# Spare bf16 matmuls on TensorE around the last routing step of a fused attention and expert kernel

## The diff under test

A helper multiplies the first 128 bf16 pieces of the fp32 identity matrix by themselves, n times, into a bank from which the attention's values had been read. The products are not used. It is called at three places of TensorE's instruction stream: 16 times behind the last `fold`, 28 times between the expert counts and the wait for the slot products' inputs, and 60 times behind the slot products. `mm` is the matmul instruction.

```diff
+BUSY = (16, 28, 60)
...
+            def keep_busy(n):
+
+                for _ in range(n):
+                    mm(o_bank[0][:, 0:P], ident[:, :].bitcast(BF16)[:, 0:P], ident[:, :].bitcast(BF16)[:, 0:P], start=True, stop=True)
+
...
                     if step == "fold":
                         fold(c, i)
+                        if c == NCH - 1 and i == TT - 1:
+                            keep_busy(BUSY[0])
...
                         mm(a_bank[1][:, 0:E], onesb[:, :], which, start=(n == 0), stop=(n == TT))
+                    keep_busy(BUSY[1])
                 pe.wait_ge(what_made, c + 1)
...
                 if c == NCH - 1:
                     ins.then_inc(slots_full, 1)
+                    keep_busy(BUSY[2])
```

## The program it belongs to

```python
x = x + xattn(layernorm(x), ctx, mask, Wq, Wkv, Wproj, bproj)      # 16 heads
xf = layernorm(x).reshape(N, D)
probs = softmax(xf @ router_w.T);  chosen_e = argmax(probs)
pos = cumsum(one_hot(chosen_e))[chosen_e] - 1;  kept = pos < C      # C = 384
buf = zeros(E, C, D).at[chosen_e, clip(pos)].add(xf * kept)
h = gelu(buf @ w1 + b1);  eo = h @ w2 + b2                          # F = 1024
x = x + eo[chosen_e, clip(pos)] * (max(probs) * kept)
```

## Where the time went without the edit

| | before |
|---|---|
| time, median of 3 runs | 316.75 us (316.72 to 316.76) |
| time of the profiled execution | 316.55 us |
| span of the profiled execution | 314.8 us |
| mean granted TensorE clock | 0.97 |
| TensorE busy | 281.8 us (90%) |
| VectorE busy | 210.4 us (67%) |
| ScalarE busy | 180.9 us (57%) |
| GpSimd busy | 151.4 us (48%) |
| TensorE's share of the chain that ended last | 77% |

### Profiler output for the unedited kernel

The page is one execution under the profiler, slowest core; times in us unless marked ns, Lnnn a source line. Parts: engine busy times, 40 slices in busy tenths (PEclk is TensorE's granted clock), DMA queues, the critical chain, the costliest instruction groups (busy, mean ns, idle before and its releaser), DMA issues.

```text
span 314.8 us, 5552 instructions
## 1 busy us (share of the span) xinstructions
PE 281.8 (90%) x1846; PEld 198.4 (63%) x1846; DVE 210.4 (67%) x507; ACT 180.9 (57%) x336; POOL 151.4 (48%) x217
## 2 busy tenths in 40 slices
PE   1889799989999999999999912999999999999991
PEld 0636346454463536534443702999999999999991
DVE  2788185557897838877679762678674866373780
ACT  6443944745426634254836433589793979393970
POOL 6689994774014100000010047348989686838182
PEclk9999999999999999999999965799999999999999
DMA  7965179001380056000303666465566666630000
GB/s 244 267 154 128 24 166 300 4 2 46 80 186 0 1 172 168 0 3 17 123 2 134 234 174 213 101 237 176 178 191 222 193 213 162 221 93 19 25 23 13
DMA packets 31764, 38.63 MB, mean 123 GB/s; under 512 B 7107, under 2 KB 25047, under 8 KB 31729
## 3 DMA queue, kind: packets, MB, share of 16 engines
q1 hardware_dynamic: 29425, 33.05, 35.5%
q0 software_dynamic: 2304, 5.14, 5.7%
HBM read 24.93 MB, written 8.03 MB: 105 GB/s over the span
## 4 chain that ended last, share of the span: by engine, by line
PE 77%; DVE 8%; ACT 7%; DMA 3%; issue 2%; POOL 2%; POOLq 0%; ACTq 0%; DVEq 0%
PE bank L1241 15%; PE bank L1259 14%; PE bank L1006 6%; PE bank L1030 5%; PE bank L969 4%; PE bank L1009 4%; PE bank L970 4%; PE bank L1033 4%; PE bank L1107 4%; PE bank L903 3%; PE bank L1013 2%; PE bank L1220 2%; PE bank L893 2%; DMA xg<-rows,tok_load 1%; PE bank L975 1%
## 5 line engine op out<-in xcount | busy, mean ns | idle before, releaser
L1385 ACT ACTIVATE pt<-bank 128x512 f32<-128x512 f32 x80 | 46.5, 597 | 45.3 <-PE bank L1009 35.4
L1625 DVE TENSOR_REDUCE mx<-bank 128x4 f32<-128x512 f32 x64 | 41.8, 683 | 11.7 <-PE bank L970 11.2
L1532 ACT ACTIVATE h<-bank,b1T 128x256 f32<-128x256 f32 (+1 forms) x64 | 34.5, 539 | 23.2 <-PE bank L1241 21.5
L846 POOL TENSOR_TENSOR w_lo<-w_sb,w_hi 128x512 fp32r<-128x512 f32 x26 | 32.8, 1291 | 23.7 <-ACT w_hi L1539 23.7
L1259 PE MATMUL bank<-w_hi,h_hi 128*128 128x256 f32 x136 | 40.5, 298 | 0.2 <-DVE h_lo L1900 0.2
L1259 PE MATMUL bank<-w_hi,h_lo 128*128 128x256 f32 x136 | 38.3, 282 | 0.0
L1259 PE MATMUL bank<-w_lo,h_hi 128*128 128x256 f32 x136 | 38.3, 281 | 0.0
L786 POOL TENSOR_SCALAR var<-xr 128x1 f32<-128x1 f32 (+1 forms) x7 | 1.6, 226 | 73.6 <-DVE xr L1682 57.9
L1009 PE MATMUL bank<-qs,ks_main 128*128 128x512 f32 x64 | 36.2, 580 | 0.0
L970 PE MATMUL bank<-kd_hi,q_hi 128*128 128x512 f32 x64 | 35.0, 583 | 0.0
L1533 ACT ACTIVATE h_hi<-bank,b1T 128x256 fp32r<-128x256 f32 (+1 forms) x64 | 34.6, 540 | 0.0
(11 more groups left out here) (214 smaller groups left out, 620.3 us busy)
## 6 DMA issues: line engine op xcount, KB each, us to landing
w_sb<-in_L_ffn_w_dram SPq DMA_DIRECT2D x16, 1024.0 KB, 5.6
qs<-q_hi SPq DMA_DIRECT2D x32, 128.0 KB, 2.4
xr<-in_x_dram SPq DMA_DIRECT2D x4, 512.0 KB, 5.1
qs<-q_lo SPq DMA_DIRECT2D x16, 128.0 KB, 2.4
out_dram<-xr SPq DMA_DIRECT2D x4, 512.0 KB, 4.0
rows<-xr SPq DMA_DIRECT2D x3, 520.0 KB, 3.4
ks_main<-k_dram SPq DMA_DIRECT2D x12, 64.0 KB, 2.2
wkv_sb<-in_L_xattn_Wkv_dram SPq DMA_DIRECT2D x1, 512.0 KB, 5.1
```

Source lines behind the costliest of these rows:

```text
L846: p.tensor_tensor(w2_lo[e % 2][:, fs, :], w2_sb[e % 2][:, fs, :], w2_hi[e % 2][:, fs, :].bitcast(F32), ALU.subtract).then_inc(w2lo_made, 1)
L1385: a.activation(pt[:, n % UN, :], st_bank[n % 2][:, :], ACT.Exp, scale=SCALE).then_inc(exp_done, 1)
L1532: a.activation(h32[:, f % HB, 0:width], h_bank[f % 4][:, 0:width], ACT.Gelu, bias=b_)
L1625: v.tensor_reduce(mx[:, t, 4 * u:4 * u + 4], scan_bank(c, n)[:, :].rearrange("p (h m) -> p h m", h=4), AX_X, ALU.max).then_inc(scan_read, 1)
```

## Measured

Change in run time: +1.1%.

The changed kernel took 320.5 us in the median of six runs (320.1 to 322.6); the kernel before took 317.04 us in six (the three of the table above and three more). The ratio is 1.0114 with a 95% interval of 1.0094 to 1.0134: slower by about 3.5 us. The forecast was 316.4 us.

What follows compares the result with a forecast made beforehand. VectorE's split of the second weights was taken to pace the first expert, capping a held clock's gain at 1.8 us. With the clock expected to fall in the third gap, about 0.3 us remained: 316.4 us, range 314.6 to 316.9.

Steps and rivals of the forecast that it cites:

- all fit their gaps and delay nothing: TensorE's gaps behind the last projection: at full rate 16 spare matmuls take 0.9 us, 28 take 1.6, 60 take 3.4.
- The clock: Granted TensorE clock: holds over two gaps, falls in the third (about 3 us idle), leaving most of 5.1 us at half rate.
- The small gain that the forecast kept: Whole kernel: about 0.3 us remains if the clock falls just before the first expert, giving 316.4 us.
- bringing the list 0.15 us forward: Behind the second gap: slot products at full rate bring the list forward by 0.15 us.
- The value of a held clock: First expert: a clock held throughout gives 1.8 us, paced by VectorE's split of the second weights; rival total 314.9 us.
- The strongest way to a slower kernel: Third gap: 60 matmuls at half rate take 7.2 us, holding up the transpose 0.6 us, no clock won; 317.4 us.

## Afterwards

### Why the prediction was wrong

**The main cause.** The change lost 3.5 us through the length of TensorE's program, not through the work. It adds 208 instructions. The same number with hardly any work (matmuls 8 columns wide) took 319.86 us against 316.76 before, almost the whole loss. Filling the same gaps with 44 instructions (eleven long fp32 matmuls) took 315.64 us against 317.03: faster by 1.4 us. It is not the number alone: with 256 added instructions and more work the kernel took 318.21 us against 316.76, less of a loss than with 208.

**The step that failed: "all fit their gaps and delay nothing".** The forecast compared the matmuls' durations with TensorE's idle time, and that comparison was right: 16 took 1.06 us, 28 took 1.72 and 60 took 3.51 by the trace (0.9, 1.6 and 3.4 were forecast; 0.62 less 0.2 us for eight is 0.053 us each and not the 0.057 given, and the trace shows 0.056 from one to the next). It left out the loads of instructions (20 of 16 KB on the page before): the cost of the program's length stood at nothing, and no rival named it. In the profiled executions the loss has three parts: the first gather landed 1.28 us later, the last expert's first layer began after a new wait of 1.20 us, and the time rose by 1.05 us more than the span, with a program load behind the end.

How far each part is shown: both kernels with 208 added instructions had the wait at the last expert and the higher time above the span; the kernel with 44 had neither, nor had the two with 256, though more matmuls ran in them. So these two go with where the loads fall in TensorE's work. With 208 added instructions the last loads within the span came at 1764 and 1779 weight loads less the added ones, and one more behind the end; with none, and with 256, they came at 1775 or 1776 and at 1821, with 44 at 1775 and 1817, and none behind the end. Adding 256 instructions brought one load more and left the others behind the gap within 11 weight loads of their places; adding 208 did not.

What ended the wait of 1.20 us is not shown. TensorE's program does branch there (`pe.If` stands ahead of each expert's first layer), but no load in the record ends at that moment. The last load ahead of the wait had ended 0.47 us before it, and TensorE went on 1.67 us after that load's end; with matmuls 8 columns wide these were 0.65 and 1.69 us. In the four kernels without the wait the last load to end ahead of the same place had ended over 4 us before it. That TensorE waited for what this load brought fits these figures, but no run tests it.

The gather's delay goes with a load in its way. In four kernels (the change, the one with matmuls 8 columns wide and the two with 256 added instructions) a load started between 190.6 and 191.8 us, and the gather took 5.8 to 6.0 us, with one of its sixteen parts 1.1 to 1.5 us behind the others. In the two without such a load (the kernel before and the one with eleven long matmuls) it took 4.54 and 4.85 us, with no part behind. That the load held up that one part, and how, is argued from this; no run tests it.

**The clock: right where forecast, in part by luck.** The forecast was that the clock would hold over the first two gaps, fall in the third, of which about 3 us would stay idle, and be at half rate for the first expert. It stood at 1.00 over the first two, fell at 194.3 us and came back at 201.1. But the late gather had made the idle time 4.52 us. When the first transpose began in the kernel before, at 193.66 us, the clock of the changed kernel was still at full rate, and it fell 0.6 us later. Whether it would have fallen without the delay is open: with 84 matmuls of 160 columns, which left 2.30 us idle, it held over the gap and fell 2.5 us after the first transpose had started. In the six traces the granted clock around these gaps was 0.50 or 1.00, with values between (0.57, 0.61, 0.76, 0.77, 0.81 and the like) only in slices in which it changed.

The small gain that the forecast kept, 0.3 us, rested in part on slot products at full rate bringing the list 0.15 us forward. They took 0.36 us in place of 0.39, and the gather started 0.02 us earlier.

**The value of a held clock: right.** The forecast put it at 1.8 us, paced by VectorE. With the long fp32 matmuls the clock held, and from the first transpose to the resumed second layer of the first expert it took 11.96 us (194.33 to 206.29) in place of 13.69 (193.66 to 207.35): 1.73 us. The whole kernel kept 1.4 us of it. Filling the third gap with 84 matmuls of 160 columns, at 256 more instructions, kept nothing: 317.21 us against 316.76. The gather, with a load in its way, took 1.5 us longer, and the clock, which fell late, was at half rate for 3.4 us.

**The strongest way to a slower kernel** was named as spare matmuls at half rate that overrun their gap. They ran at a granted clock of 1.00 and ended 4.5 us before the transpose, so the loss came another way.

### What to carry to other kernels

Filling idle time on an engine costs program as well as time: count the instructions, and look where the loads of the instruction queue fall afterwards, above all near a DMA that the chain that ended last waits for (the first gather landed 1.28 us later here), at a place like the last expert's first layer (a wait of 1.20 us) and near the end (1.05 us more outside the span). Only 44, 208 and 256 added instructions were tried here; what another number costs depends on where it moves the loads. To keep TensorE's clock up, use few long instructions rather than many short ones (44 added instructions gained 1.4 us here, 208 lost 3.5), and reach up to the moment at which the work starts: filling that left 0.81 us idle held the clock at 1.00, and filling that left 4.52 us idle gave nothing back. When a change in one place moves the time in places far behind it, compare the instruction queue of the two traces before blaming the work.

### What the runs showed of the hardware that was not expected

A gather with one 16 KB program load of 0.9 us in its way took 1.0 to 1.5 us longer than one without. A load behind the last instruction went with more device time outside the span: time less span was 1.70 to 1.88 us in all runs, with a span on record, of the kernel before and of the three variants with 44 or 256 added instructions; with 208 it was 2.49 to 2.99 us in all runs but one, which had 1.92. That the load causes it is argued from this. A mean granted clock that rises (0.970 to 0.984) went with a slower kernel.
